# A transformer block on one core: Q and K parts without a stop in DRAM, gate products in two steps, and a new order of the work

### What does this kernel compute?

```python
mod = (silu(c) @ wmod).reshape(4, 6, 1, 256)        # sa, ca, ga, sb, cb, gb; ga and gb kept off zero
h = layernorm(x) * (1 + ca) + sa
q, k, v = split(h @ in_proj.T + in_proj_bias)       # 16 heads of 16
scores = q @ k.T * 16 ** -0.5 + (key - query) * slope[head]
attn = maximum(softmax(where(key > query, -inf, scores)), 1e-10)
x = x + ga * ((attn @ v) @ out_w.T + out_b)
h = layernorm(x) * (1 + cb) + sb
w_full = softmax(top2(h @ gate_w.T)), zero for the other experts
for each expert e:
    h1 = h @ w1.T + 2 * h @ a1[e].T @ b1[e].T
    h3 = h @ w3.T + 2 * h @ a3[e].T @ b3[e].T
    act = silu(h1) * h3
    ffn += w_full[e] * (act @ w2.T + 2 * act @ a2[e].T @ b2[e].T)
x = x + gb * ffn
```

### What does the change do?

The parts are no longer written to a scratch tensor in DRAM and read back as rows. Each 16 rows of `QA` and `KA` are now filled by one transfer from `qk_p` in SBUF, six for Q and six for K per half tile (before: two writes, six reads for Q, three for K). `hi` of the next tile now waits until the rows have landed. The gate product, so far two linked VectorE instructions in one step, becomes the steps `s0`/`s1` and `g0`/`g1`. The plan's cost of `mask` goes from 1.3 to 0.62, and constants and shifts are new; the instruction of `mask` is unchanged.

```diff
-        FIRST, PACE_A, FIRST_F, PACE_F, AHEAD = 23.8, (14.0, 25.2), 76.0, 9.72, 23.6
-        SHIFT = dict(down_t=11, ..., h1T=8, ..., u=4, lcopy=-4, log=2, ..., lora1=-4, ..., h2T=4, ..., att=-4, t0=-4, weigh=8)
+        FIRST, PACE_A, FIRST_F, PACE_F, AHEAD = 24.0, (15.0, 25.2), 76.0, 9.72, 21.6
+        SHIFT = dict(down_t=11, ..., h1T=7, ..., u=3, lcopy=-4, log=19, ..., lora1=4, ..., h2T=2, ..., att=-6, t0=-4, weigh=12, s1=-14, lrow=-8, mask=-4, floor=1, logit=-1, regroup=-2, write=8, gw0=4, top=2, b2=8, zinv=-8, lset=-8)
...
-                step("sp", "write", s, n, cost=1.1, aim=ahead + n, after=[("split", s, n), ...], lag=5.0)
                 if s == 0:
-                    step("act", "regroup_k", n, cost=1.5, aim=ahead + n, after=[("write", s, n)], lag=3.0)
-                step("sp", "regroup", s, n, cost=3.2 if s == 0 else 4.2, aim=ahead + n, after=[("write", s, n), ...], lag=4.0)
+                    step("act", "regroup_k", n, cost=3.0, aim=ahead + n, after=[("split", s, n)], lag=3.0)
+                step("sp", "regroup", s, n, cost=3.0 if s == 0 else 6.0, aim=ahead + n, after=[("split", s, n), ...], lag=3.0)
...
         def rows_of_keys(queue, s, n, landed):
-            for row, many in K_RUNS:
-                queue.dma_start(KA[row * DH:(row + many) * DH, keys_of(s // 2, s % 2), n * HK:(n + 1) * HK, :],
-                                scratch[KT + n, s % 2, 0:many].rearrange("c (d h) q -> (c d) h q", d=DH)).then_inc(sem[f"{landed}_{n}"], 16)
+            for row, part in enumerate(PARTS_K):
+                queue.dma_start(KA[row * DH:(row + 1) * DH, keys_of(s // 2, s % 2), n * HK:(n + 1) * HK, :],
+                                qk_p[:, KT + n, part, :]).then_inc(sem[f"{landed}_{n}"], 16)
...
-                    sp.wait_ge(sem[f"parts_out_{n}"], 32 * (s + 1))
...
-                    for row, many, part in Q_RUNS:
-                        for i in range(many):
-                            sp.dma_start(QA[(row + i) * DH:(row + i + 1) * DH, s % 2, heads, :],
-                                         scratch[n, s % 2, part].rearrange("(d h) q -> d h q", d=DH)).then_inc(sem[f"rows_landed_{n}"], 16)
+                    for row, part in enumerate(PARTS_Q):
+                        sp.dma_start(QA[row * DH:(row + 1) * DH, s % 2, n * HK:(n + 1) * HK, :],
+                                     qk_p[:, n, part, :]).then_inc(sem[f"rows_landed_{n}"], 16)
...
+                elif kind in ("s0", "s1"):
...
+                    need(f"tanh{slot}", n + 1)
+                    stt(out=sil[m0:m0 + m, slot, :], in0=sil[0:m, slot, :], scalar=1.0, in1=bank_of("base", n)[0:m, 0:HS], op0=ALU.add,
+                        op1=ALU.mult).then_inc(sem[f"sig{slot}"], 1)
                 elif kind in ("g0", "g1"):
...
-                    linked(stt(out=sil[m0:m0 + m, slot, :], in0=sil[0:m, slot, :], scalar=1.0, in1=hidden[0:m, 0:HS], op0=ALU.add, op1=ALU.mult))
+                    need(f"sig{slot}", n + 1)
```

More of the change, by code:

```diff
@@ L119, in adaln_block @@
     K_RUNS = ((0, 3), (3, 2), (5, 1))
-    Q_DMAS = sum(many for _, many, _ in Q_RUNS)
+    PARTS_Q = [part for _, many, part in Q_RUNS for _ in range(many)]
+    PARTS_K = [part for _, many in K_RUNS for part in range(many)]
     def p1_units(u, g):
@@ L164, in rows_landed @@
     def rows_landed(s):
-        return 16 * (Q_DMAS * (s + 1) + len(K_RUNS) * s)
+        return 16 * (len(PARTS_Q) * (s + 1) + len(PARTS_K) * s)
     def octet(s, k):
@@ L175, in timetable @@
     def timetable():
-        FIRST, PACE_A, FIRST_F, PACE_F, AHEAD = 23.8, (14.0, 25.2), 76.0, 9.72, 23.6
-        SHIFT = dict(down_t=11, share=10, p2=-4, h1T=8, down_o=12, lse=2, hi=-4, xhat2=-1, max=-1, pickT=5, h2=1, lora0=1, u=4, lcopy=-4, log=2, v=4, v_sb=-4, x1=-1, pick=-1, gw1=2, split=16, um1=2, lora1=-4, qk=-2, exp2=-9, h2T=4, g1=-2, t1=-4, att=-4, t0=-4, weigh=8)
+        FIRST, PACE_A, FIRST_F, PACE_F, AHEAD = 24.0, (15.0, 25.2), 76.0, 9.72, 21.6
+        SHIFT = dict(down_t=11, share=10, p2=-4, h1T=7, down_o=12, lse=2, hi=-4, xhat2=-1, max=-1, pickT=5, h2=1, lora0=1, u=3, lcopy=-4, log=19, v=4, v_sb=-4, x1=-1, pick=-1, gw1=2, split=16, um1=2, lora1=4, qk=-2, exp2=-9, h2T=2, g1=-2, t1=-4, att=-6, t0=-4, weigh=12, s1=-14, lrow=-8, mask=-4, floor=1, logit=-1, regroup=-2, write=8, gw0=4, top=2, b2=8, zinv=-8, lset=-8)
         t = Timetable(8, SHIFT)
@@ L220, in timetable @@
                 step("pe", "qk", s, n, cost=1.75, aim=ahead + n, after=[("h1", s), ("in", "wqkv")], take=True)
-                step("act", "hi", s, n, cost=0.75, aim=ahead + n, after=[("qk", s, n), s and ("write", s - 1, n)])
+                step("act", "hi", s, n, cost=0.75, aim=ahead + n, after=[("qk", s, n), s and ("regroup", s - 1, n), s == 1 and ("regroup_k", n)])
                 step("dve", "split", s, n, cost=1.8, aim=ahead + n, after=[("hi", s, n)], gives=("qk", s, n))
-                step("sp", "write", s, n, cost=1.1, aim=ahead + n, after=[("split", s, n), s > 1 and ("regroup", s - 2, n)], lag=5.0)
                 if s == 0:
-                    step("act", "regroup_k", n, cost=1.5, aim=ahead + n, after=[("write", s, n)], lag=3.0)
-                step("sp", "regroup", s, n, cost=3.2 if s == 0 else 4.2, aim=ahead + n, after=[("write", s, n), s > 1 and ("p2", s - 2, N2[u] * (n + 1) // 2 - 1)], lag=4.0)
+                    step("act", "regroup_k", n, cost=3.0, aim=ahead + n, after=[("split", s, n)], lag=3.0)
+                step("sp", "regroup", s, n, cost=3.0 if s == 0 else 6.0, aim=ahead + n, after=[("split", s, n), s > 1 and ("p2", s - 2, N2[u] * (n + 1) // 2 - 1)], lag=3.0)
         for b in range(B):
@@ L262, in timetable @@
                         part = i % G2[u] - 1
-                        step("pool", "mask", s, g, part, cost=1.3, aim=aim, after=[("exp2", s, i)])
+                        step("pool", "mask", s, g, part, cost=0.62, aim=aim, after=[("exp2", s, i)])
                     for part, (c0, c1, at) in enumerate(FLOORS[u]):
@@ L300, in timetable @@
                 step("act", "t0", n, cost=0.27, aim=aim, after=[("lora0", n), n and ("g0", n - 1)])
-                step("dve", "g0", n, cost=0.72, aim=aim, after=[("t0", n), n >= NTURN and ("down_t", n - NTURN), n >= NTURN and ("gw1", n - NTURN)])
+                step("dve", "s0", n, cost=0.37, aim=aim, after=[("t0", n)])
+                step("dve", "g0", n, cost=0.36, aim=aim, after=[("s0", n), n >= NTURN and ("down_t", n - NTURN), n >= NTURN and ("gw1", n - NTURN)])
                 step("pe", "lora1", n, cost=0.86 if full else 0.5, aim=aim + 1, after=[("g0", n), ("um1", s)])
                 step("act", "t1", n, cost=0.27, aim=aim + 1, after=[("lora1", n), n and ("g1", n - 1)])
-                step("dve", "g1", n, cost=0.72, aim=aim + 1, after=[("t1", n)], gives=("base", n))
+                step("dve", "s1", n, cost=0.37, aim=aim + 1, after=[("t1", n)])
+                step("dve", "g1", n, cost=0.36, aim=aim + 1, after=[("s1", n)], gives=("base", n))
                 step("pool", "gw0", n, cost=0.8, aim=aim + 1, after=[("g0", n), ("pickWT", s), n and ("gw1", n - 1)])
@@ L323, in adaln_block @@
         ps = ctx.enter_context(nc.psum_tensor("ps", [P, 8, 512], F32))
-        scratch = nc.dram_tensor("qk_scratch", (NQK, 2, 3, P, HS), BF16, kind="Internal").ap()
         ident, masks = sb("ident", [P, P]), sb("masks", [P, 640])
@@ L382, in adaln_block @@
             silu_ready mod_ps modt_ready grow_ps g_rows gwide_ps gates_ready slope_wide const_ready select_ready bq_scaled
-            dve_chain pool_chain ln1_log ln1_seed rstd1_ready xhat1_ready h1T_ps h1_ready qk_ps qk_hi qk_res qk_split parts_out_0 parts_out_1
+            dve_chain pool_chain ln1_log ln1_seed rstd1_ready xhat1_ready h1T_ps h1_ready qk_ps qk_hi qk_res qk_split
             rows_landed_0 rows_landed_1 first_keys_landed_0 first_keys_landed_1 v_ps v_ready vsuf_ready x_biased
@@ L387, in adaln_block @@
             pickw_ps pickWT_ready pickd_ready pickw_ready u_ps um0_ready um1_ready
-            lora0_ps lora1_ps tanh0 tanh1 act1_ready act2_ready gw0_ready gw1_ready gsum_ready down_t_ps down_o_ps tm_ready b2_ps
+            lora0_ps lora1_ps tanh0 tanh1 sig0 sig1 act1_ready act2_ready gw0_ready gw1_ready gsum_ready down_t_ps down_o_ps tm_ready b2_ps
             result_ready stored""".split()
@@ L492, in _ @@
                         load(xs[:, NB:, :], xv[:, NB:, :], "x_rest_in")
-                elif kind == "write":
+                elif kind == "regroup":
                     s, n = key
                     need("qk_split", 2 * s + n + 1)
[L496 to L501, removed]
-                    sp.wait_ge(sem[f"parts_out_{n}"], 32 * (s + 1))
                     if s > 1:
                         need("p2_ps", nth2(s - 2, N2[s % 2] * (n + 1) // 2 - 1))
-                    for row, many, part in Q_RUNS:
-                        for i in range(many):
-                            sp.dma_start(QA[(row + i) * DH:(row + i + 1) * DH, s % 2, heads, :],
```

(24 more changed lines are left out.)

### Where does the old version spend its time?

One profiled execution on the slowest core, in us unless ns is written; L12 is line 12 of the kernel. 1 busy time (PEld: TensorE's weight loads), 2 busy tenths in 40 slices (PEclk: granted clock), 3 DMA queues, 4 the chain that ended last, 5 costly groups with the idle time before them and its releaser, 6 DMA issues.

```text
span 558.7 us, 10970 instructions
## 1 busy us (share of the span) xinstructions
PE 508.8 (91%) x3632; PEld 387.9 (69%) x3632; DVE 420.7 (75%) x1317; ACT 308.5 (55%) x932; POOL 284.7 (51%) x544
## 2 busy tenths in 40 slices
PE   3975986979999999999998899999999999999996
PEld 2742454867777776777776677766777788788883
DVE  6599688977899699799879995888874763834633
ACT  2259885239378487766885578476583521212210
POOL 8545535344466365664665347374535434434543
PEclk9975587999999999999999899999999999999999
DMA  8675900420230015024000231400000000000000
GB/s 243 170 189 105 291 18 0 117 57 1 83 90 21 2 31 142 1 63 129 3 1 3 88 103 35 139 2 2 21 3 3 1 19 1 1 20 0 8 13 20
DMA packets 29626, 31.24 MB, mean 56 GB/s; under 512 B 6017, under 2 KB 25217, under 8 KB 29569
## 3 DMA queue, kind: packets, MB, share of 16 engines
q1 hardware_dynamic: 27840, 27.59, 17.5%
q0 software_dynamic: 1440, 2.16, 1.4%
q10 hardware_dynamic: 288, 0.79, 0.6%
HBM read 21.81 MB, written 8.39 MB: 54 GB/s over the span
## 4 chain that ended last, share of the span: by engine, by line
PE 49%; DVE 31%; ACT 12%; issue 4%; DMA 1%; POOL 1%; SPq 1%; POOLq 0%; DVEq 0%; ACTq 0%
PE ps L1175 9%; PE ps L1162 8%; ACT ps L689 6%; PE ps L1091 5%; DVE ps L870 5%; PE ps L1195 4%; ACT prob L711 4%; PE ps L1025 4%; DVE prob L880 3%; PE ps L1187 2%; PE ps L1188 2%; PE ps L1107 2%; PE ps L1070 2%; DVE act L949 2%; DVE sil L945 2%
## 5 line engine op out<-in xcount | busy, mean ns | idle before, releaser
L689 ACT ACTIVATE ps<-ps,shift 128x256 f32<-128x256 f32 (+3 forms) x256 | 129.4, 523 | 42.8 <-DVE shift L870 42.6
L870 DVE CUSTOM_DVE_ANT_0 ps<-ps,masks 128x256 f32<-128x256 f32 (+3 forms) x256 | 118.8, 517 | 21.5 <-PE ps L1054 16.8
L711 ACT ACTIVATE prob<-ps 128x512 f32<-128x512 f32 x160 | 83.6, 626 | 11.2 <-PE ps L1070 11.1
L1175 PE MATMUL ps<-um,b 128*128 128x256 f32 x320 | 83.9, 386 | 4.0 <-DVE act L949 3.7
L1162 PE MATMUL ps<-h2T,w 128*128 128x256 f32 x352 | 84.6, 381 | 0.2
L945 DVE SCALAR_TENSOR_TENSOR sil<-sil,ps 128x256 f32<-128x256 f32 (+1 forms) x96 | 40.1, 418 | 59.4 <-ACT sil L760 34.5
L1162 PEld LDWEIGHTS ps<-h2T,w 128*128 128x128 f32 x352 | 64.9, 190 | 9.3 <-issue 0.4
L636 POOL TENSOR_TENSOR gsum<-act,pickWT 128x256 f32<-128x256 f32 (+1 forms) x48 | 38.7, 807 | 63.1 <-DVE act L949 63.1
L1175 PEld LDWEIGHTS ps<-um,b 128*128 128x128 f32 x320 | 57.5, 190 | 15.8 <-DVE act L949 4.7
L610 POOL TENSOR_SCALAR_AFFINE_SELECT prob<-prob 128x512 f32<-128x512 f32 x64 | 47.8, 767 | 39.9 <-ACT prob L711 39.9
L629 POOL TENSOR_TENSOR gw<-act,pickWT 128x256 f32<-128x256 f32 (+1 forms) x48 | 36.2, 754 | 53.8 <-DVE act L949 50.6
(11 more groups left out here) (150 smaller groups left out, 914.0 us busy)
## 6 DMA issues: line engine op xcount, KB each, us to landing
qk_scratch<-qk_p SPq DMA_DIRECT2D x32, 192.0 KB, 2.3
QA<-qk_scratch SPq DMA_DIRECT2D x96, 64.0 KB, 2.3
KA<-qk_scratch SPq DMA_DIRECT2D x14, 192.0 KB, 2.9
result<-xs SPq DMA_DIRECT2D x8, 256.0 KB, 2.2
KA<-qk_scratch SPq DMA_DIRECT2D x14, 128.0 KB, 3.0
xs<-in_x SPq DMA_DIRECT2D x1, 1536.0 KB, 8.2
w<-in_w13T SPq DMA_DIRECT2D x1, 1408.0 KB, 6.3
prob<-in_wmod POOLq DMA_DIRECT2D x1, 1024.0 KB, 10.9
```

The lines of the kernel that those rows point to most:

```text
L689: last = activation(scores, scores, ACT.Exp, scale=-1.0, bias=shift[:, s % 2, h, blk % 2:blk % 2 + 1], accum_out=zsum[:, s % 2, h, blk % 2 ...
L711: activation(prob_of(s, g)[:, at * 512:(at + 1) * 512], bank_of("p2", s, i), ACT.Exp).then_inc(sem["p2_exp"], 1)
L870: last = nc.vector.tensor_tensor_reduce(out=scores, in0=scores, in1=qmask[:, S - wide:S], scale=-1.0, scalar=3.3e38, op0=ALU.add, op1=ALU. ...
L1175: last = mm(dst[:, j * HS:(j + 1) * HS], b13[:, c0 + j * P:c0 + (j + 1) * P], um[:, s % 2, 2 * slot + j, :], start=False, stop=True, skip_ ...
```

### What were the times without the change?

| | before |
|---|---|
| time, median of 3 | 560.41 us (560.16 to 561.02) |
| profiled execution | 560.54 us, span 558.7 us |
| TensorE busy | 508.8 us (91%) |
| VectorE busy | 420.7 us (75%) |
| ScalarE busy | 308.5 us (55%) |
| GpSimd busy | 284.7 us (51%) |
| chain that ended last | TensorE 49%, VectorE 31%, ScalarE 12% |

### What was predicted before the run?

TensorE was taken to bound the kernel from about 130 us, ScalarE with the first softmax before. 6 - 2.5 + 1.5 = 5 us won gave 555.4 us, range 550.5 to 560.0.

### Faster or slower?

Slower: a run takes 0.64% more time than it did.

The changed kernel takes 563.87 us (median of 4 runs, 563.39 to 564.78), the kernel before 560.29 us in the same series: a ratio of 1.0064, 95% interval 1.0052 to 1.0076. It is slower by 3.6 us, where 555.4 us were forecast.

What follows compares the result with a forecast made beforehand.

Steps and rivals of the forecast that it cites:

- The new order: Whole plan: the changed order of steps may win or lose about 1 us; counted as 1.5 us won.
- 6 us won: First tile: direct transfers put the first half's rows in place at about 29 us, exponentials some 6 us earlier.
- 2.5 lost: ScalarE at the start: twelve K transfers for six, plus gate copies and second tile's work in its full stretch; 2 to 3 us.
- scores began at 35.20 and the first exponential at 38.87: First tile: twelve Q transfers took 5.87 us to issue, so that scores and the first softmax began at these times.
- The 3.64 us hop by way of DRAM: First tile: parts go to DRAM at 22.44, reads into QA start at 26.08; this 3.64 us was to disappear.
- Time won before ScalarE starts that softmax should move the whole program: First softmax, where ScalarE is the limit: an earlier start lets TensorE reach its dense part, from about 130 us, earlier.
- the strongest way to the other side: Order moves many steps; if TensorE's 4.92 idle us per 100 grow by 1.7, 7 us lost, 562.4 us; slower: 0.12.
- slack for the longer issue: Later tiles: the hop has slack and SyncE issues 12 transfers for 11, so nothing was counted.
- 0.49 us: First tile: assumed issue time of each direct transfer, 5.87 / 12, with six per half for Q.

### Why was the prediction wrong?

**The sign was wrong, and the main cause is the order.** Forecast were 555.4 us; measured were 563.87 us for 560.29. The new order was counted as 1.5 us won, and the transfers as 6 us won and 2.5 lost. With the direct transfers and a second buffer for tile 1's parts in both kernels, the order of before takes 560.87 us and the new order, with the gate's steps in it, 564.95 us: the order costs 4.1 us, as much as the whole loss.

**The step that failed first: "scores began at 35.20 and the first exponential at 38.87", read as if the rows had been waited for.** This made the shorter way of the rows worth some 6 us. But the row of 38.87 says that ScalarE waited for VectorE, and these rows of the kernel before say what VectorE and TensorE were at:

```profile
35.20 2.17 PEld L1052 LDWEIGHTS ps<-KA,QA 102*128 102x128 bf16 x20 [0.76 <-issue]
...
36.42 1.64 DVE L847 TENSOR_TENSOR qk_p<-qk_r,qk_p 128x512 bf16<-128x512 f32 x1
...
37.98 0.42 DVE L870 CUSTOM_DVE_ANT_0 ps<-ps,masks 128x256 f32<-128x256 f32 x1
```

VectorE finished tile 1's split at 38.06 us, after V, and only then took the first maximum. The scores of 35.20 were issued behind the products that spread the gates ga and gb, with no DMA as what released them. The 3.64 us hop by way of DRAM lay on no chain to the first exponential. Two runs show it: with the transfers direct, the order of before and the buffer not in the way, the first exponential came at 39.52 us for 38.87 and the time was 560.87 us for 560.96, so the 6 us were nothing; with the hop kept and only the aims of the plan changed it came at 35.98. What sets the start is what stands ahead of it on the engines.

**A new wait was overlooked.** The copy in DRAM also freed the SBUF tile early. With the direct transfers in the order of before, ScalarE could round tile 1 only when tile 0's transfers had landed, at 32.33 and 38.74 us for 28.35 and 29.79; the softmax started at 42.55 us, and the time was 563.91 us for 560.55; a second buffer for tile 1 took all of that back. In the changed kernel the same buffer moved the start by 1.1 us and the end not at all (564.95 us), so there this wait is not what costs. That the change took 3.6 us and the direct transfers alone 3.4 us is a coincidence of two causes.

**"Time won before ScalarE starts that softmax should move the whole program" holds for one order only.** In the order of before, 3.68 us of delay stood at the end as 3.5 us. In the new order the start is 3.2 us late, but at 100 us TensorE has done more matmuls than before (476 for 436), at 200 us as many (1,198 for 1,195), and at 291 us both kernels begin tile 4's output product (290.98 and 291.12). The late start is made up, and the loss comes in the part where TensorE is busy throughout.

**How the new order loses.** This is read from rows, and only in part. Between 100 and 300 us TensorE does 1,503 matmuls for 1,553, so that its lead of 40 at 100 us is gone. Then the Q and K products of tile 6 come at 312.10 us for 300.81, and those of the last tile at 354.06 for 337.11 and 342.71. The last tile's closing line of 14 exponentials, which both kernels have, starts at 440.92 us for 433.11, and its output product at 454.07 for 448.65. A smaller part is the clock: 14 exponentials of tile 5 follow each other from 343.65 us, TensorE is busy 3.22 of the 4 us from 346, its granted clock is at half from 350 to 353 us, and a product with V takes 2.53 us for 1.72, about 1.7 us in all with the product ahead of it. The Trainium skill's page "TensorE: Matmul & The Clock Gate", Part 1, says that the throttled state is the default and activity lifts it. This stretch is in line with that: 0.50 was granted right after TensorE had been fed at ScalarE's pace.

**That the aims are at fault is shown on one side only.** The kernel before with the new aims alone took 565.85 us for 560.24, so they cost without the transfers and without the gate's steps. But the changed kernel with the aims of before took 583.04 us. It looks as if aims and step costs had been fitted to each other. Neither half of the new plan is better alone, and how much is due to the gate's two steps inside the order stays open, as no run has them alone.

**What was right:** the strongest way to the other side was named as the order, at 562.4 us; a slower kernel was given a chance of 0.12. Its mechanism, more idle time of TensorE in the dense part, holds for some stretches (6.30 idle us for 4.92 between 230 and 330 us) but not in all: over the whole span TensorE is idle 49.6 us for 49.9, and the difference stands in its busy time, 513.2 us for 508.8, for the same 3,632 matmuls. So the nearness of 562.4 to the measured time is in part luck. Later tiles do have slack for the longer issue, as was counted: with the second buffer for tile 1 the direct transfers cost nothing over the whole program (ratio 0.9997).

### What carries over to other kernels?

Before a transfer is shortened, read what ended the wait of the instruction that should gain: if it is an engine, as here, the transfer buys nothing until that engine's list is changed. A copy that looks like a detour may also be what frees a buffer; ask what will hold the source when it goes. An order planned from costs and aims is one thing: when a step's cost or a predecessor changes, the whole order changes, and a gain of a few microseconds in one place has to be measured against what the new order does far behind it.

### What did the runs show of the hardware that was not expected?

A direct transfer of 64 KB from SBUF to SBUF holds its issuer longer than one of the same size from DRAM. Over the whole span, duration of an issue in ns (least, median, most), before:

```profile
L507 SPq DMA_DIRECT2D QA<-qk_scratch x96: 302/420/867, 26.1 to 358.6; - x96
```

and after:

```profile
L500 SPq DMA_DIRECT2D QA<-qk_p x96: 546/599/1551, 22.0 to 370.0; - x96
```

The prediction took 0.49 us and should have taken 0.60. The source pieces are 512 bytes (one row of 256 bf16 on each of 128 partitions), where DRAM gave rows of 4 KB; the packets went from 29,626 to 39,097 while the bytes fell from 31.24 to 24.95 MB. A tile's rows so need 24 issues of 0.6 us, about 15 us of SyncE's queue, and a small transfer issued behind them has to wait: in the changed kernel with the aims of before, TensorE waited 9.2 us in all, at most 3.8 at once, for rows of softmax sums, some of which were issued right behind four groups of six. That the issue grows with the number of pieces is not shown, as the two kinds of transfer also differ in where they read.
